# First half of six output-projection chunks multiplied in plain fp32 instead of split high/low parts

### What does this kernel compute?

```python
y = (y_intra + y_inter).reshape(B, H, L, D).transpose(0, 2, 1, 3)
rms = jnp.sqrt(jnp.mean(jnp.square(y), axis=-1, keepdims=True) + RMS_EPS)
y = y / rms * gnorm_w
gate = (hidden_states @ Wg.T).reshape(B, L, H, D)
y = y * (gate * jax.nn.sigmoid(gate))
return y.reshape(B, L, H * D) @ Wo.T
```

### Which lines change?

For `o` chunks 0 to 5 the first half (k-tiles 0 and 1) is not split. TensorE multiplies the raw fp32 tile by `left_whole`, a new fp32 copy of the first half of the turned `z`, with one plain fp32 product for each k-tile in place of three fp32r ones. ScalarE leaves out one `w_high` half for each of these chunks and writes the turned `z` in two pieces of 256 columns; VectorE leaves out one `w_low` half and computes `left_low` over 256 columns instead of 512. The second half stays as it was. The raw tile of such a chunk is freed when TensorE is done with the chunk, not when its `w_low` is done. All other chunks are untouched, `o` 6 and 7 among them.

```diff
--- before.py
+++ after.py
@@ -84,6 +84,11 @@
 BANK = {chunk: i for i, chunk in enumerate(BANKED)}
 
 
+WHOLE = set()
+HALF_WHOLE = {("o", g) for g in range(NG - 2)}
+PARTS = [() if chunk in WHOLE else (1,) if chunk in HALF_WHOLE else tuple(range(HALVES)) for chunk in ORDER]
+
+
 def due(most):
 
     slots = [[] for _ in ORDER]
@@ -95,7 +100,8 @@
 HIGH_DUE, LOW_DUE = due(LEAD), due(LOW_LEAD)
 
 
-LOW_DONE = [HALVES * (c + 1) for c in range(NCHUNK)]
+PART_COUNT = [sum(len(parts) for parts in PARTS[:c]) for c in range(NCHUNK + 1)]
+PART_DONE = {(c, h): PART_COUNT[c] + i + 1 for c, parts in enumerate(PARTS) for i, h in enumerate(parts)}
 
 
 COLUMNS = {}
@@ -151,6 +157,7 @@
     ident, const = sb("ident", [P, P]), sb("const", [P, NCONST])
 
     left_high, left_low = sb("left_high", [P, 2, WIDE], F32R), sb("left_low", [P, 2, WIDE], F32R)
+    left_whole = sb("left_whole", [P, KH * P])
 
     stats, mean_var, norm_col = sb("stats", [P, HALVES, 6]), sb("mean_var", [P, 2]), sb("norm_col", [P, 8])
     eps = sb("eps", [P, 1])
@@ -279,7 +286,10 @@
         for c, (kind, g) in enumerate(ORDER):
             if c >= RAW:
 
-                sp.wait_ge(dve_low, LOW_DONE[c - RAW])
+                if len(PARTS[c - RAW]) == HALVES:
+                    sp.wait_ge(dve_low, PART_COUNT[c - RAW + 1])
+                else:
+                    sp.wait_ge(pe_chunk, c - RAW + 1)
             if c == 0:
                 sp.dma_start(raw[:, 0, half(0), :], d[kind][g][:, half(0), :]).then_inc(ld_first, 16)
                 sp.dma_start(raw[:, 0, half(1), :], d[kind][g][:, half(1), :]).then_inc(ld_raw[0], 16)
@@ -304,14 +314,15 @@
 
     @block.scalar
     def _(act):
-        def high(c, halves=range(HALVES)):
-
-            if c >= SPLIT:
+        def high(c, halves=None):
+
+            halves = PARTS[c] if halves is None else halves
+            if halves and c >= SPLIT:
                 act.wait_ge(pe_chunk, c - SPLIT + 1)
             for h in halves:
                 if c == 0 and h == 0:
                     act.wait_ge(ld_first, 16)
-                elif h == 0 or c == 0:
+                elif h == halves[0] or c == 0:
                     act.wait_ge(ld_raw[c % RAW], 16 * (c // RAW + 1))
                 act.activation(w_high[:, c % SPLIT, half(h), :], raw[:, c % RAW, half(h), :],
                                ACT.Copy).then_inc(act_high, 1)
@@ -396,7 +407,12 @@
             act.wait_ge(pe_tz, g + 1)
             if g >= 1:
                 act.wait_ge(pe_chunk, chunk_done("o", g - 1))
-            act.activation(left_high[:, 0, :], ps_turn[:, :], ACT.Copy, scale=half_gnorm[:, :]).then_inc(act_zt, 1)
+            first, second = half_wide
+            if ("o", g) in HALF_WHOLE:
+                act.activation(left_whole[:, :], ps_turn[:, first], ACT.Copy, scale=half_gnorm[:, :])
+                act.activation(left_high[:, 0, second], ps_turn[:, second], ACT.Copy, scale=half_gnorm[:, :]).then_inc(act_zt, 1)
+            else:
+                act.activation(left_high[:, 0, :], ps_turn[:, :], ACT.Copy, scale=half_gnorm[:, :]).then_inc(act_zt, 1)
 
         def store(kind, g):
 
@@ -588,8 +604,10 @@
 
         def low(c, which=None):
 
-            for h in range(HALVES) if which is None else (which,):
-                dve.wait_ge(act_high, HALVES * c + h + 1)
+            for h in PARTS[c] if which is None else (which,):
+                if h not in PARTS[c]:
+                    continue
+                dve.wait_ge(act_high, PART_DONE[c, h])
                 dve.tensor_tensor(w_low[:, c % SPLIT, half(h), :], raw[:, c % RAW, half(h), :],
                                   w_high[:, c % SPLIT, half(h), :].bitcast(F32), ALU.subtract).then_inc(dve_low, 1)
 
@@ -684,8 +702,9 @@
 
         def low_z(g):
             dve.wait_ge(act_zt, g + 1)
-            dve.scalar_tensor_tensor(out=left_low[:, 0, :], in0=ps_turn[:, :], scalar=half_gnorm[:, :],
-                                     in1=left_high[:, 0, :].bitcast(F32), op0=ALU.mult,
+            cols = half_wide[1] if ("o", g) in HALF_WHOLE else slice(0, WIDE)
+            dve.scalar_tensor_tensor(out=left_low[:, 0, cols], in0=ps_turn[:, cols], scalar=half_gnorm[:, :],
+                                     in1=left_high[:, 0, cols].bitcast(F32), op0=ALU.mult,
                                      op1=ALU.subtract).then_inc(dve_zt, 1)
 
         def add_scores(g):
@@ -981,7 +1000,7 @@
     def _(pe):
         def wait_parts(c, h):
 
-            pe.wait_ge(dve_low, LOW_DONE[c] - (h == 0))
+            pe.wait_ge(dve_low, PART_DONE[c, h])
 
         def multiply(kind, g, out, left, first, last, amid={}):
 
@@ -989,10 +1008,15 @@
             for k in range(KT):
                 if k in amid:
                     amid[k]()
-                if k % KH == 0:
-                    wait_parts(c, k // KH)
-                parts = w_high[:, c % SPLIT, k, :], w_low[:, c % SPLIT, k, :]
-                mm = product3(pe, out, left(k), parts, first and k == 0, last and k == KT - 1)
+                if k // KH in PARTS[c]:
+                    if k % KH == 0:
+                        wait_parts(c, k // KH)
+                    parts = w_high[:, c % SPLIT, k, :], w_low[:, c % SPLIT, k, :]
+                    mm = product3(pe, out, left(k), parts, first and k == 0, last and k == KT - 1)
+                else:
+                    if k % KH == 0:
+                        pe.wait_ge(ld_raw[c % RAW], 16 * (c // RAW + 1))
+                    mm = pe.matmul(out, left(k), raw[:, c % RAW, k, :], start=first and k == 0, stop=last and k == KT - 1)
             mm.then_inc(pe_chunk, 1)
 
         def multiply_halves(kind, g, left):
@@ -1040,7 +1064,10 @@
             def left(k):
                 if last_group and k == KH:
                     pe.wait_ge(dve_at, NG + 1)
-                return left_high[:, slot, k * P:(k + 1) * P], left_low[:, slot, k * P:(k + 1) * P]
+                cols = slice(k * P, (k + 1) * P)
+                if (kind, g) in HALF_WHOLE and k < KH:
+                    return left_whole[:, cols]
+                return left_high[:, slot, cols], left_low[:, slot, cols]
 
             if last_group:
                 multiply_halves(kind, g, left)
```

### What does the profiler show before the change?

The page is one execution under the profiler, slowest core; times in us unless marked ns, Lnnn a source line. Parts: engine busy times, 40 slices in busy tenths (PEclk is TensorE's granted clock), DMA queues, the critical chain, the costliest instruction groups (busy, mean ns, idle before and its releaser), DMA issues.

```text
span 296.6 us, 4254 instructions; the slowest of 8 cores (294.0 to 296.6 us)
## 1 busy us (share of the span) xinstructions
PE 280.9 (95%) x1403; PEld 223.0 (75%) x1411; DVE 271.4 (91%) x414; ACT 237.5 (80%) x446; POOL 51.9 (17%) x44
## 2 busy tenths in 40 slices
PE   6778899999999999999899999999999998989996
PEld 2456677777777878777688888888888876768885
DVE  2489799999999999998999989989999998999992
ACT  3389699779779788995999998987987786867840
POOL 1041016415235145050002101101101000000000
PEclk9979799999999999999999999999999999999999
DMA  6999999999969888989889999999987963899101
GB/s 156 275 352 338 348 328 345 333 341 323 325 233 283 257 299 281 284 302 296 313 233 303 335 344 336 350 348 317 305 291 272 301 225 133 276 296 323 66 0 35
DMA packets 13414, 82.30 MB, mean 277 GB/s; under 512 B 1744, under 2 KB 2256, under 8 KB 3920
## 3 DMA queue, kind: packets, MB, share of 16 engines
q1 hardware_dynamic: 13392, 82.03, 83.9%
HBM read 81.76 MB, written 0.26 MB: 277 GB/s over the span
## 4 chain that ended last, share of the span: by engine, by line
PE 61%; DVE 27%; DMA 4%; issue 3%; ACT 3%; SPq 1%; DVEq 0%; ACTq 0%
DVE w_low L593 17%; PE ps_proj L120 11%; PE ps_proj L122 11%; PE ps_proj L121 10%; PE ps_out L120 5%; PE ps_out L121 5%; PE ps_out L122 5%; PE ps_turn L1069 4%; DMA raw<-in_v 4%; PE ps_score L1169 2%; PE ps_y L1180 2%; PE ps_y L1129 2%; ACT w_high L316 2%; PE ps_side L1069 1%; PE ps_score L1119 1%
## 5 line engine op out<-in xcount | busy, mean ns | idle before, releaser
L593 DVE TENSOR_TENSOR w_low<-raw,w_high 128x1024 fp32r<-128x1024 f32 x150 | 191.0, 1316 | 8.3 <-ACT w_high L316 8.1
L316 ACT ACTIVATE w_high<-raw 128x1024 fp32r<-128x1024 f32 x150 | 149.6, 1062 | 10.8 <-DMA raw<-in_k 3.6
L120 PE MATMUL ps_proj<-w_high,xt_high 128*128 128x512 f32 x152 | 67.1, 441 | 5.6 <-DVE w_low L593 3.3
L122 PE MATMUL ps_proj<-w_high,xt_low 128*128 128x512 f32 x152 | 61.3, 403 | 0.0
L121 PE MATMUL ps_proj<-w_low,xt_high 128*128 128x512 f32 x152 | 61.3, 403 | 0.0
L120 PEld LDWEIGHTS ps_proj<-w_high,xt_high 128*128 128x128 f32 x152 | 29.6, 195 | 16.0 <-DVE w_low L593 6.3
L122 PEld LDWEIGHTS ps_proj<-w_high,xt_low 128*128 128x128 f32 x152 | 29.7, 195 | 6.9
L121 PEld LDWEIGHTS ps_proj<-w_low,xt_high 128*128 128x128 f32 x152 | 29.7, 195 | 6.8 <-issue 1.7
L120 PE MATMUL ps_out<-w_high,left_high 128*128 128x512 f32 x76 | 32.3, 425 | 1.3 <-DVE left_low L753 0.9
L121 PE MATMUL ps_out<-w_low,left_high 128*128 128x512 f32 x76 | 30.1, 395 | 0.0
L122 PE MATMUL ps_out<-w_high,left_low 128*128 128x512 f32 x76 | 30.0, 395 | 0.0
(11 more groups left out here) (196 smaller groups left out, 412.4 us busy)
## 6 DMA issues: line engine op xcount, KB each, us to landing
raw<-in_gu SPq DMA_DIRECT2D x10, 1024.0 KB, 5.7
raw<-in_q SPq DMA_DIRECT2D x8, 1024.0 KB, 14.7
raw<-in_gate SPq DMA_DIRECT2D x8, 1024.0 KB, 13.7
raw<-in_o SPq DMA_DIRECT2D x8, 1024.0 KB, 8.2
raw<-in_xk SPq DMA_DIRECT2D x8, 1024.0 KB, 6.5
raw<-in_xv SPq DMA_DIRECT2D x8, 1024.0 KB, 7.2
raw<-in_xq SPq DMA_DIRECT2D x8, 1024.0 KB, 8.3
raw<-in_xo SPq DMA_DIRECT2D x8, 1024.0 KB, 7.4
```

The source lines that it names most:

```text
L120: pe.matmul(out, lh, rh, start=first, stop=False)
L122: return pe.matmul(out, ll, rh, start=False, stop=last)
L316: act.activation(w_high[:, c % SPLIT, half(h), :], raw[:, c % RAW, half(h), :], ACT.Copy).then_inc(act_high, 1)
L593: dve.tensor_tensor(w_low[:, c % SPLIT, half(h), :], raw[:, c % RAW, half(h), :], w_high[:, c % SPLIT, half(h), :].bitcast(F32), ALU.subtr ...
```

### How fast was the old version?

| what | value |
|---|---|
| time, median of 3 runs | 298.13 us (297.9 to 298.36) |
| time of the profiled execution | 298.39 us |
| its span, slowest of 8 cores | 296.6 us (others from 294.0) |
| TensorE busy | 280.9 us, 95% |
| VectorE busy | 271.4 us, 91% |
| ScalarE busy | 237.5 us, 80% |
| GpSimd busy | 51.9 us, 17% |
| chain that ended last | PE 61%, DVE 27%, DMA 4%, issue 3%, ACT 3% |
| DMA | 82.30 MB, mean 277 GB/s |

### What was predicted before the run?

The prediction took TensorE to set the pace where the change acts, with VectorE nearly level. It summed 298.13 + 1.9 for plain products - 0.7 for ended waits to 299.3 us, range 298.1 to 300.4 us.

### Faster or slower?

Change in run time: +0.26%.

| | before | after |
|---|---|---|
| time, median | 298.03 us | 298.86 us |
| time of the profiled execution | 298.39 us | 298.85 us |
| its span, slowest core | 296.6 us | 297.1 us |
| chain: PE, DVE | 61%, 27% | 70%, 19% |
| VectorE busy | 271.4 us | 264.0 us |

The ratio after to before is 1.0026, with a 95% interval of 1.0017 to 1.0036: slower by 0.5 to 1.1 us.

A forecast was written before the change was run, and what follows sets the result against it.

The forecast's parts named there:

- The price of the product: In the changed `o` chunks: plain products cost TensorE +0.16 us per k-tile, +0.32 per chunk, +1.9 us for six.
- The place: From 75 to 123 us: TensorE sets the pace at 11.43 us per group, and VectorE needs about the same.
- What comes back: TensorE's waits for VectorE: 0.27 us in the 11.70 us group, about as much or more before 80 us; 0.7 together.
- The reason for it: In the changed groups: taking work from VectorE ends TensorE's waits for it, 0.7 us together.
- the prediction's 1.7 us for each group: VectorE's saving in six groups: one w_low half, about 1.42 us, plus part of left_low; ten us in all.
- VectorE's relief is not carried past the `z` of that group: After the last group: the chain runs from TensorE's values through squares into unchanged splits; VectorE's earlier relief does not carry.
- its strongest rival: Before 57 us and around 125 to 137 us TensorE also loses waits: 3 us back, 297.0 us; faster 0.13.

### Why was the prediction right, and where its reason was wrong?

The main cause of the slowdown is the plain fp32 product on TensorE: two of them take 1.77 us on the chain where six fp32r products took 1.45 us. With only the products put into the kernel before, and all splitting left in place, the time rose from 298.15 to 299.09 us, ratio 1.0035 (1.0022 to 1.0048); the full change gives 1.0026 (1.0017 to 1.0036), overlapping. The prediction summed to +1.2 us, and the medians of before and after differ by 0.83 us.

A group below is one round of the first block: TensorE's products for a `q`, a `gate` and a third chunk with all that stands between. Six groups hold a changed `o` chunk. Their periods, from one scores product to the next, were 12.09, 11.46, 12.00, 11.70, 11.46 and 11.46 us before and 12.38, then five times 11.77 us, after.

1. The price of the product. The prediction took 0.86 us for a plain product, from the scores, against 0.70 us for three fp32r ones: +0.32 us for each chunk, +1.9 us for six. This held: a group without waits costs TensorE 11.77 us instead of 11.45. The Trainium skill, page "FP8 and Floating Point Precision", section "TensorE Precision Notes", states that true FP32 makes four passes through the array. By that and 0.235 us for one fp32r product the estimate would be 0.94 us; the measured 0.86 to 0.89 us decides.

2. The place. The prediction said that TensorE already sets the pace where the change acts, with VectorE nearly level. That held too. With VectorE's work reduced as in the change but TensorE at its old number of fp32r products, five groups ran at 11.43 to 11.47 us and no faster, though VectorE was busy for 263.4 us in place of 271.4.

3. What comes back. The prediction took off 0.7 us for waits for VectorE that end. The size was right: the group of 12.00 us became 11.77 instead of 12.32, and that of 11.70 became 11.77 instead of 12.02, together 0.80 us. The first group gave back almost nothing, 12.09 to 12.38 us. Its wait for `prob` comes too early: TensorE is through it before it reaches the first plain product, and in VectorE's order the first w_low half left out stands behind this `prob`. The kernel after, core 5 (in brackets the idle time before an instruction and what ended it):

```profile
51.80 1.16 PE L1156 MATMUL ps_y<-v_tok,prob 128*128 128x128 f32 x8 [0.34 <-DVE prob L688]
...
56.44 1.94 PE L1019 MATMUL ps_out<-raw,left_whole 128*128 128x512 f32 x4
```

The kernel before has the same wait of 0.34 us at 52.51. The six groups sum to +1.1 us.

4. The reason for it failed. The prediction credited VectorE's relief. With the products alone, and VectorE doing all its old work, these two groups took 11.77 us as well. VectorE's round was 11.43 us, so a TensorE that needs 11.77 us lets it catch up without any relief: with the products alone the time from the end of `prob` to the ps_y that needs it grew from 0.29 to 0.63, 0.95 and 1.21 us in successive groups; in the last three of these it was 0.15 to 0.16 us before, without a rise. In the kernel before, VectorE's order has extra pieces right ahead of `prob` in both groups: the low part of the context (0.60 us) in the first, and two small pieces for the router and the mask (0.27 us together) in the second. These are about the 0.54 and 0.24 us by which the two periods exceed 11.46. That these pieces make the waits is read from the timelines and was not tried by a run. The timelines of the first stretch, before (core 6), then with the products alone (core 1):

```profile
74.64 0.68 DVE L844 TENSOR_TENSOR ctx_low<-ctx_raw,ctx_high 128x512 fp32r<-128x512 f32 x1
75.24 0.68 DVE L670 TENSOR_TENSOR prob<-ps_score,decay 128x512 f32<-128x512 f32 x1
...
75.97 1.16 PE L1129 MATMUL ps_y<-v_tok,prob 128*128 128x128 f32 x8 [0.30 <-DVE prob L670]
```

```profile
74.23 0.68 DVE L848 TENSOR_TENSOR ctx_low<-ctx_raw,ctx_high 128x512 fp32r<-128x512 f32 x1
74.83 0.68 DVE L674 TENSOR_TENSOR prob<-ps_score,decay 128x512 f32<-128x512 f32 x1
...
75.75 1.05 PE L1137 MATMUL ps_y<-v_tok,prob 128*128 128x128 f32 x8
```

The second stretch, before (core 6):

```profile
86.67 0.21 DVE L848 TENSOR_TENSOR router<-router_raw,router 128x64 fp32r<-128x64 f32 x1
86.81 0.21 DVE L851 TENSOR_SCALAR bar<-mask_words 128x128 f32<-128x128 uint8 x1
86.94 0.68 DVE L670 TENSOR_TENSOR prob<-ps_score,decay 128x512 f32<-128x512 f32 x1
```

In the first stretch before, `prob` ends at 75.92 and TensorE's ps_y starts at 75.97, after a wait. With the products alone `prob` ends at 75.51, and ps_y starts at 75.75, 0.24 us later, with no wait for it.

5. The relief is worth something, but not beside the products. With VectorE and ScalarE relieved as in the change and TensorE at its old number of products, the kernel took 297.04 us against 298.15, ratio 0.9965 (0.9954 to 0.9977): the same two waits, 0.85 us over the six groups. Two measures that each end the same wait do not add: the six groups sum to 71.2 us with the products alone and in the full change alike. The relief was also smaller than the prediction's 1.7 us for each group, ten in all: VectorE's busy time fell from 271.4 to 264.0 us. The w_low half left out behind the first changed `prob` costs 1.13 us (two take 2.34 us, one 1.21), not the 1.42 us taken from a slower stretch of three. This term was not in the sum, so the forecast did not suffer.

6. What was ruled out. Freeing the six raw tiles late, alone, gave 297.99 us against 298.15, ratio 1.0002 (0.9987 to 1.0016), with all periods as before. After the last group the chain is the same before and after: VectorE's relief is not carried past the `z` of that group, as the prediction said. Nor did its strongest rival come true, that TensorE also loses its waits before 57 us and around 125 to 137 us: the wait for `prob` at 52 us stays at 0.34 us, and one for left_low at 133 us goes from 0.39 to 0.41 us. The chains behind the last group, first before (core 6), then after (core 5):

```profile
125.36 0.69 DVE z L683
126.05 6.49 DVE w_low L593 x4
132.54 0.66 DVE left_low L687
```

```profile
125.78 0.69 DVE z L701
126.47 6.48 DVE w_low L611 x4
132.96 0.66 DVE left_low L706
```

Still open: the six groups sum to +1.1 us and the medians differ by 0.83 us; the interval, 0.5 to 1.1 us, reaches both. The spans of the profiled executions differ by only 0.5 us, and what offsets the six groups lies ahead of them: the slowest core began the first of the six at 48.37 us before and at 47.67 after, 0.70 us earlier, and from the last group's scores product to the end it took 178.1 and 178.2 us. The first scores product starts anywhere from 33 to 36 us on the eight cores of either kernel; whether the earlier start is more than this spread, no run shows. With the relief alone the six groups and the medians also differ a little, by 0.85 and 1.1 us.

### What carries over to other kernels?

Find the engine whose own work, summed without waits, makes up the period of a repeated stage: here TensorE's 11.45 us, with VectorE's round of 11.43 us just below it and VectorE shown busy all the time. An exchange that takes work from the other engine and adds 0.32 us to this one costs 0.32 us for each round, less only the waits that it ends. Before crediting such a wait to the relief, ask whether the longer period alone would end it. Relief of the engine that does not set the pace pays only the waits that it ends: alone, about 8 us less work on VectorE brought 1.1 us.

### What did the runs show of the hardware?

A share of busy time near 100% was no sign of the limit: with the products alone VectorE was shown busy for 59.95 of 60 us while five groups ran at TensorE's 11.77 us. It had fallen behind and was catching up, about 0.3 us in a round, so it had no gaps and still held nobody up.

A plain fp32 product of 128x128 by 128x512 took 0.86 to 0.89 us in a row, an fp32r one 0.23 to 0.24 us, both at a granted clock of 1.00: three fp32r products (0.70 us) are cheaper than one plain.

GpSimd's small power operation (128 x 4) took half as long in the changed groups. First before (core 6), then after (core 5), from the timelines:

```profile
80.63 4.39 DVE L593 TENSOR_TENSOR w_low<-raw,w_high 128x1024 fp32r<-128x1024 f32 x3
80.77 2.00 POOL L947 TENSOR_TENSOR inverse_rms<-mean_square,minus_half 128x4 f32<-128x4 f32 x1
```

```profile
79.25 1.02 POOL L966 TENSOR_TENSOR inverse_rms<-mean_square,minus_half 128x4 f32<-128x4 f32 x1 [0.50 <-ACT mean_square L404]
79.48 4.33 DVE L611 TENSOR_TENSOR w_low<-raw,w_high 128x1024 fp32r<-128x1024 f32 x3
```

Before, it starts 0.14 us after a w_low and takes 2.00 us; after, it starts 0.23 us ahead of one and takes 1.02 us. Spans on GpSimd are rough, and no run here varied this order alone. The Trainium skill, page "SBUF — State Buffer", section "Who interferes with whom", states that a VectorE instruction with two SBUF inputs contends with a GpSimd one that reads SBUF, and that issue order decides which is blocked; w_low reads two SBUF tiles, and the trace agrees. None of it is on the path here: with the products alone the power operation still has a mean of 2.01 us, and the periods are those of the full change to 0.02 us.
